# First-layer bias as a TensorE product, two ReLU operations per group, gates for all early groups: a spiking feed-forward kernel on one core

## The chip, the core and the metric

The kernel runs on one core of one Trainium2 chip. The metric is the device time of one execution in microseconds. Every row shown comes from one profiled execution on that core.

## The reference

Only the layer is shown that does the work; `x` is 32 x 256 x 256, `cond` 32 x 256, `W1` 256 x 1024, `W2` 1024 x 256, all fp32.

```python
rates = relu(x) * 0.001                      # 32 sequences, 256 steps, 256 channels
def step(voltage, rate_t):                   # scanned over the 256 steps
    spikes = voltage
    for _ in range(4):
        voltage = voltage + rate_t
        spikes = floor(voltage)
        voltage = voltage - spikes
    return voltage, spikes                   # the last substep's spikes
h = relu((spikes / 0.001) @ W1 + b1)
out = x + h @ W2 + b2
```

Spikes are rare. A token without a spike has the same output, `x` plus a constant "resting" row, and only tokens with a spike need the two products.

## The kernel before, in words

The 32 sequences are worked in 8 groups of four, 1024 tokens each, in a pipeline three groups deep that is written out by hand: each engine's block lists the stages in the order in which that engine runs them, and engines meet at semaphores. `g` is the group, `ahead(g, n, stage)` puts a stage of group g+n into the turn of group g. Every engine takes its own list strictly in order.

For one group: SyncE loads x (lines 201 to 210). TensorE transposes it into PSUM (`turn`, line 241) and ScalarE makes `rates` of it (`make_rates`, line 400), each rate written twice. VectorE runs eight scans (`scans`, line 529), which give running sums, and `make_third` (line 548). The spikes come from those in one of two ways. In groups 0 and 1, and in half 1 of group 7, VectorE compares in one operation (`make_spikes`, line 558). In the rest ScalarE makes two bf16 gates, `full` from the sums (`open_full`, line 410) and `room` from the third (`open_room`, line 418), and VectorE joins them (`join_gates`, line 568). `weigh` (TensorE, line 262) and `tell` (VectorE, line 542) find out whether some sum is in doubt; GpSimd's `make_sure` reads that and releases the count.

TensorE counts spikes per token (`count`, line 253); VectorE marks active tokens (line 575) and ranks them with TensorE (`rank`, lines 271 and 272, then `make_place`, line 584), and builds the one-hot `pick` (line 598). ScalarE brings the transposed spikes to SBUF (line 424), TensorE gathers the active tokens into 128 slots (`fill_slots`, lines 289 and 292), ScalarE copies them (`keep_slot_in`, line 435) and finds their rows (lines 428 and 431). The first layer has 8 blocks of 128 columns in two PSUM halves (`inner`, line 299; fp32, so two instructions for each 128-deep half of the product). After block 1 TensorE does `weigh` for the next group, so the rest of the layer waits for that group's last scan. ScalarE takes each block through a ReLU of its own with the scale 1/0.001 and a b1 column (`relu`, line 445). The second layer (`outer`, line 304) starts from a constant row, b2 less the resting row, laid by three bf16 products of a three-way split (`outer_bias`, line 308). The result is copied (`keep_rows`, line 442) and added to the output by GpSimd's indirect DMA (line 713). The output with resting rows is stored by SyncE after a GpSimd DMA has added them to x (`rest`, line 745).

Before the first group, TensorE transposes b1 (line 336), ScalarE makes the resting hidden layer and the b1 columns of it (lines 471 and 472), and TensorE computes the resting row (lines 344 to 347). GpSimd splits b2 in six steps (`bias_step`, lines 673 and 753 to 761), after it has issued the first two `rest` transfers; TensorE waits for it at line 356, just ahead of its loop over the groups:

```python
            pe.wait_ge(w1_loaded, 16)
            pe.wait_ge(bias_step, 6)
            for g in range(GROUPS):
```

## Time and profile before

| what | us |
|---|---|
| median of 3 runs | 152.95 |
| lowest and highest | 152.31, 155.59 |
| the profiled execution | 151.71 |
| its span, first to last instruction | 149.9 |
| VectorE busy | 120.1 |
| TensorE busy | 116.1 |
| ScalarE busy | 99.7 |
| GpSimd busy | 33.0 |

Times in a timeline are counted from the span's start, in us. PE is TensorE, PEld its weight loads, DVE VectorE, ACT ScalarE, POOL GpSimd; L529 is line 529. A timeline merges neighbours of one kind: "x3" are three instructions, and the time before the engine's name is that from the start of the first to the end of the last. Instructions of one engine overlap by their start-up, so the mean duration of one is a little longer than the pitch of a row of them. What stands in brackets is how long the engine had been idle before, and what released it. The clock column shows the granted clock of TensorE: 1.00 is 2.4 GHz and 0.50 is 1.2 GHz.

### The profile page before, as it was taken

The page shows a single profiled execution, that of the slowest core. Times are in us where ns is not written, and L with a number is a line of the kernel's source. Part 1 is how long each engine was busy: PE and PEld are TensorE (multiplying, and loading weights), DVE is VectorE, ACT ScalarE, POOL GpSimd, SP SyncE. Part 2 cuts the span into 40 slices and gives each one's busy share as a digit, 9 for nine tenths or more (in the row PEclk, how much of TensorE's full clock was granted, in tenths as well). Part 3 has the DMA queues.
Part 4 walks back from the last instruction along what each step waited for, and adds up shares of the span by engine and source line. Part 5 has one row for each costly group of instructions (what it writes and reads, how often), then busy time and mean ns, then how long its engine had stood idle before and what let it go on. Part 6 is the DMA issues. An engine that isn't in the chain of part 4 may idle for free.

```text
span 149.9 us, 2752 instructions
## 1 busy us (share of the span) xinstructions
PE 116.1 (77%) x1029; PEld 101.2 (68%) x1029; DVE 120.1 (80%) x167; ACT 99.7 (67%) x172; POOL 33.0 (22%) x44
## 2 busy tenths in 40 slices
PE   0757695505999599968995999599959979999900
PEld 0436474505988498858893988498849868889800
DVE  0599999998959997999999999997999999520000
ACT  3395507510398878899988998869889984554300
POOL 7000003980030403040304032303040313004040
PEclk9999959985799959999999999959999999999985
DMA  3999910899929993999499959995975496400101
GB/s 97 314 389 420 415 56 0 157 188 187 310 39 247 270 319 97 202 269 275 104 237 271 297 97 262 317 379 148 186 134 237 83 184 152 179 4 6 19 3 25
DMA packets 10247, 28.40 MB, mean 189 GB/s; under 512 B 1064, under 2 KB 3954, under 8 KB 10226
## 3 DMA queue, kind: packets, MB, share of 16 engines
q1 hardware_dynamic: 6832, 18.88, 35.1%
q0 software_dynamic: 3328, 9.21, 34.5%
q8 instruction: 13, 0.21, 0.5%
q14 instruction: 8, 0.07, 0.1%
q10 hardware_dynamic: 66, 0.04, 0.1%
HBM read 10.52 MB, written 9.44 MB: 133 GB/s over the span
## 4 chain that ended last, share of the span: by engine, by line
DVE 55%; PE 30%; issue 6%; ACT 3%; POOL 3%; POOLq 0%; DVEq 0%
DVE sums L529 36%; PE ps_h L299 15%; DVE third L548 8%; PE ps_y L304 5%; DVE spikes L568 3%; DVE pick L598 3%; PE ps_x L241 3%; PE ps_s L277 2%; DVE spikes L558 2%; PE ps_y L308 1%; ACT spikes_t L424 1%; PE ps_m L292 1%; POOL out_dram L713 1%; PE ps_m L253 1%; ACT room L418 1%
## 5 line engine op out<-in xcount | busy, mean ns | idle before, releaser
L529 DVE TENSOR_TENSOR_SCAN sums<-rates,v_scan 128x512 f32<-128x512 f32 x64 | 79.9, 1276 | 1.5 <-ACT rates L400 1.5
L299 PE MATMUL ps_h<-slot_in,w_sb 128*128 128x128 f32 x256 | 37.5, 308 | 8.9 <-issue 6.9
L299 PEld LDWEIGHTS ps_h<-slot_in,w_sb 128*128 128x128 f32 x256 | 34.7, 218 | 10.6 <-issue 6.8
L304 PE MATMUL ps_y<-w_sb,hid 128*128 128x256 f32 x144 | 36.6, 404 | 0.0
L400 ACT ACTIVATE rates<-ps_x 128x1024 f32<-128x1024 f32 x32 | 31.4, 1036 | 5.6 <-PE ps_x L241 5.6
L304 PEld LDWEIGHTS ps_y<-w_sb,hid 128*128 128x128 f32 x144 | 27.0, 198 | 5.3 <-issue 2.0
L445 ACT ACTIVATE hid<-ps_h,b_col 128x128 f32<-128x128 f32 x64 | 17.8, 370 | 17.0 <-PE ps_h L299 17.0
L713 POOL DMA_INDIRECT out_dram<-rows_out,row x8 | 14.1, 1764 | 48.6 <-issue 31.2
L745 POOL DMA_DIRECT2D x_sb<-resting x8 | 10.1, 1325 | 62.8 <-PE ps_x L241 41.9
L241 PE MATMUL ps_x<-ident,x_sb 128*128 128x128 f32 x128 | 20.4, 308 | 3.8 <-DMA x_sb<-in_x_dram 3.3
L241 PEld LDWEIGHTS ps_x<-ident,x_sb 128*128 128x128 f32 x128 | 16.2, 159 | 5.6 <-DMA x_sb<-in_x_dram 4.3
L548 DVE TENSOR_TENSOR third<-sums,rates 128x1024 f32<-128x1024 f32 x16 | 19.4, 1214 | 0.0
L424 ACT COPY spikes_t<-ps_s 128x1024 f16<-128x1024 f16 x16 | 15.7, 1056 | 1.2 <-PE ps_s L277 1.2
L410 ACT ACTIVATE full<-sums,just_under 128x1024 bf16<-128x1024 f32 x11 | 14.2, 1291 | 2.1 <-DVE sums L529 2.1
L418 ACT ACTIVATE room<-third,one_up 128x1024 bf16<-128x1024 f32 x11 | 12.7, 1150 | 1.0 <-DVE third L548 0.6
L292 PE MATMUL ps_m<-pick,spikes_t 128*128 128x128 f16 x128 | 8.4, 219 | 0.0
L277 PE MATMUL ps_s<-ident,spikes 128*128 128x128 f16 x128 | 8.4, 219 | 0.0
L262 PE MATMUL ps_s<-over,ones 128*1 128x8 f16 x8 | 1.3, 167 | 8.2 <-DVE over L536 8.2
L568 DVE TENSOR_TENSOR spikes<-full,room 128x1024 f16<-128x1024 bf16 x11 | 7.4, 671 | 0.0
L262 PEld LDWEIGHTS ps_s<-over,ones 128*1 128x1 f16 x8 | 0.6, 79 | 9.8 <-DVE over L536 9.6
L292 PEld LDWEIGHTS ps_m<-pick,spikes_t 128*128 128x128 f16 x128 | 7.2, 97 | 0.0
L277 PEld LDWEIGHTS ps_s<-ident,spikes 128*128 128x128 f16 x128 | 7.2, 97 | 0.0
(67 smaller groups left out, 72.1 us busy)
## 6 DMA issues: line engine op xcount, KB each, us to landing
x_sb<-resting POOLq DMA_DIRECT2D x8, 1024.0 KB, 11.7
out_dram<-x_sb SPq DMA_DIRECT2D x16, 512.0 KB, 9.0
...
out_dram<-rows_out,row POOLq DMA_INDIRECT x8, 6.3
...
b_sb<-in_L_ffn_b_dram ACTq DMA_DIRECT2D x1, 4.0 KB
```

What stands on the lines that cost most here:

```text
L241: mm = nc.tensor.transpose(ps_x[n % 2][:, t * P:(t + 1) * P], x_sb[:, k, q * PTILES + t, half * P:(half + 1) * P], ident[:])
L277: mm = nc.tensor.transpose(ps_s[q][:, t, half * P:(half + 1) * P], token_tile(k, half, q * PTILES + t), ident16[:])
L292: mm = nc.tensor.matmul(ps_in[:, half * SLOTS:(half + 1) * SLOTS], spikes_t[:, t, half * P:(half + 1) * P], onehot(t), start=(t == 0), sto ...
L299: mm = nc.tensor.matmul(ps_h[i // HALF_I][:, i % HALF_I], w1_sb[:, half, i * P:(i + 1) * P], slot_in[:, half * SLOTS:(half + 1) * SLOTS], ...
L304: return nc.tensor.matmul(ps_y[:], hid[:, i], w2_sb[:, i], start=False, stop=(i == IK - 1))
L400: nc.scalar.activation(rates[:, k % 2, half, q * PB:(q + 1) * PB].rearrange("p b (m t) c -> p (b m) t c", t=PTILES), ps_x[n % 2][:].rearra ...
L410: nc.scalar.activation(full[:, q].rearrange("p k b s -> p k (b s)"), sums[:, k % 2, :, lot, :, 1].rearrange("p k b s -> p k (b s)"), ACT.R ...
L424: nc.scalar.copy(spikes_t[:, q * PTILES:(q + 1) * PTILES], ps_s[q][:]).then_inc(spikes_t_ready, 1)
L445: return nc.scalar.activation(hid[:, i], ps_h[i // HALF_I][:, i % HALF_I], ACT.Relu, scale=PER_DT, bias=b1_col[:, i:i + 1])
L529: nc.vector.tensor_tensor_scan(out=sums[:, k % 2, half, b].rearrange("p s c -> p (s c)"), data0=r, data1=r, initial=v0_scan[:, half, bass. ...
L548: nc.vector.tensor_tensor(third[:, k % 2, :, lot].rearrange("p k b s -> p k (b s)"), sums[:, k % 2, :, lot, :, 0].rearrange("p k b s -> p ...
L713: return nc.gpsimd.indirect_dma_start(out_rows, bass.IndirectOffsetOnAxis(row_[:, 0:1], 0), rows, None, bounds_check=last_row, oob_is_err= ...
```

## The change

- Groups 0 and 1 get their spikes from the gates too; only half 1 of group 7 keeps the compare. ScalarE's and VectorE's lists at the start are written anew for that, and `count_extra` of group 0 moves behind its pick.
- b1 is no longer a column that ScalarE adds. GpSimd splits it into three bf16 parts, laid at partitions 0, 32 and 64 of `b1_parts`, and copies three pieces of the identity into `block_col`; ScalarE spreads that to `block_of`. One bf16 product of 96 rows and 512 columns per PSUM half then lays b1 into PSUM, and the first layer's products accumulate on it.
- The scale 1/0.001 moves from the ReLU to the copy of the slots. ReLU takes a PSUM half of 512 columns at once: two operations per group instead of eight, and `hid_ready` counts halves.
- The resting hidden layer is made the same way, from two b1 products and two ReLUs.
- The constant row of the second layer is one fp32 product of `bias_rows`; the split of b2 and the wait for it are gone.
- In groups 1 to 6 the copy of the slots stands ahead of `open_room`, the finding of the rows behind it.

```diff
--- before.py
+++ after.py
@@ -87,10 +88,11 @@
         w2_sb = sb("w2_sb", [P, IK, H])
         b1_sb = sb("b1_sb", [IK, P])
         bias_rows = sb("bias_rows", [2, H])
-        bias_left = sb("bias_left", [2, 2, H])
-        bias_parts = sb("bias_parts", [2, 3, H], BF16)
-        ones_bf = sb("ones_bf", [2, P], BF16)
-        b1_col = sb("b1_col", [P, IK])
+        b1_left = sb("b1_left", [IK, 2, P])
+        b1_mid = sb("b1_mid", [IK, P], BF16)
+        b1_parts = sb("b1_parts", [PARTS_K, P], BF16)
+        block_col = sb("block_col", [PARTS_K, IK], BF16)
+        block_of = sb("block_of", [PARTS_K, IK, SLOTS], BF16)
         resting = sb("resting", [P, PTILES, H])
         ident = sb("ident", [P, P])
         ident16 = sb("ident16", [P, P], FP16)
...
@@ -294,18 +295,23 @@
                                               start=(t == 0), stop=(t == TILES - 1))
                 return mm
 
+            def inner_bias(n):
+                return nc.tensor.matmul(ps_h[n][:].rearrange("p i s -> p (i s)"), b1_parts[:],
+                                        block_of[:, n * HALF_I:(n + 1) * HALF_I].rearrange("p i s -> p (i s)"),
+                                        start=True, stop=False)
+
             def inner(i, slot_in):
                 for half in range(HK):
                     mm = nc.tensor.matmul(ps_h[i // HALF_I][:, i % HALF_I], w1_sb[:, half, i * P:(i + 1) * P],
-                                          slot_in[:, half * SLOTS:(half + 1) * SLOTS], start=(half == 0), stop=(half == HK - 1))
+                                          slot_in[:, half * SLOTS:(half + 1) * SLOTS], start=False,
+                                          stop=(half == HK - 1 and i % HALF_I == HALF_I - 1))
                 return mm
 
             def outer(i):
                 return nc.tensor.matmul(ps_y[:], hid[:, i], w2_sb[:, i], start=False, stop=(i == IK - 1))
 
             def outer_bias():
-                for part in range(3):
-                    nc.tensor.matmul(ps_y[:], ones_bf[:], bias_parts[:, part], start=(part == 0), stop=False)
+                nc.tensor.matmul(ps_y[:], ones32[0:2], bias_rows[:], start=True, stop=False)
 
             def further_rounds(g, n):
                 with pe.If(n):
...
@@ -332,13 +340,17 @@
             mm.then_inc(cond_turned, 1)
             turn(0, 0, 0, [0])
             turn(0, 0, 0, [1])
-            pe.wait_ge(small_loaded, 16 * 2)
-            nc.tensor.transpose(ps_b1, b1_sb[:], ident[0:IK, 0:IK]).then_inc(small_turned, 1)
+            pe.wait_ge(b1_step, 7)
+            pe.wait_ge(block_step, 4)
+            for n in range(2):
+                nc.tensor.matmul(ps_h[n][:].rearrange("p i s -> p (i s)"), b1_parts[:],
+                                 block_of[:, n * HALF_I:(n + 1) * HALF_I].rearrange("p i s -> p (i s)"),
+                                 start=True, stop=True).then_inc(rest_pre_ready, 1)
             turn(1, 1, 0)
             weigh(0, 0, 0)
 
             pe.wait_ge(w2_loaded, 16)
-            pe.wait_ge(rest_hid_ready, 1)
+            pe.wait_ge(rest_hid_ready, 2)
             pe.wait_ge(small_loaded, 16 * 2)
             pe.wait_ge(bias_cleared, 1)
             nc.tensor.matmul(ps_y[:], ones32[0:2], bias_rows[:], start=True, stop=False)
...
@@ -353,11 +365,12 @@
             fill_slots(0, 0, 0)
             turn(2, 2, 0, [0])
             pe.wait_ge(w1_loaded, 16)
-            pe.wait_ge(bias_step, 6)
             for g in range(GROUPS):
                 it, k = divmod(g, RING)
                 pe.wait_ge(place_step, g * 3 + 3)
                 further_rounds(g, nc.tensor.value_load(extra[0:1, k % 2:k % 2 + 1], min_val=0, max_val=TILES))
+                for n in range(2):
+                    inner_bias(n)
                 pe.wait_ge(slot_in_ready, g + 1)
                 for i in range(IK):
                     mm = inner(i, slot_in)
...
@@ -371,7 +384,7 @@
                 if early:
                     outer_bias()
                 for i in range(early):
-                    pe.wait_ge(hid_ready, g * IK + i + 1)
+                    pe.wait_ge(hid_ready, g * 2 + i // HALF_I + 1)
                     outer(i)
                 ahead(g, 1, count)
                 ahead(g, 1, lambda g, k, it: turn_spikes(g, k, it, 0))
...
@@ -406,7 +419,8 @@
 
                 lot = slice(q * PB, (q + 1) * PB)
                 act.wait_ge(summed, g * LOTS + (q + 1) * (LOTS // PARTS))
-                act.wait_ge(spikes_made, (g - 1) * PARTS + q + 1)
+                if g:
+                    act.wait_ge(spikes_made, (g - 1) * PARTS + q + 1)
                 nc.scalar.activation(full[:, q].rearrange("p k b s -> p k (b s)"),
                                      sums[:, k % 2, :, lot, :, 1].rearrange("p k b s -> p k (b s)"),
                                      ACT.Relu, scale=GATE, bias=just_under[:]).then_inc(gate_ready, 1)
...
@@ -430,10 +444,16 @@
                 act.wait_ge(step, count)
                 nc.scalar.activation(row_[:], ps_row[:, 0:1], ACT.Identity, scale=-1.0, bias=row_near[:]).then_inc(ready, 1)
 
+            def keep_slots(g, k, it):
+                act.wait_ge(gathered, g + 1)
+                nc.scalar.activation(slot_in[:], ps_in, ACT.Copy, scale=PER_DT).then_inc(slot_in_ready, 1)
+
+            def keep_row(g, k, it):
+                find_row(row[k], g, row_ready, row_step, g + 1)
+
             def keep_slot_in(g, k, it):
-                act.wait_ge(gathered, g + 1)
-                nc.scalar.copy(slot_in[:], ps_in).then_inc(slot_in_ready, 1)
-                find_row(row[k], g, row_ready, row_step, g + 1)
+                keep_slots(g, k, it)
+                keep_row(g, k, it)
 
             def keep_rows(g, k, it):
                 act.wait_ge(y_ready, g + 2)
...
@@ -441,20 +461,19 @@
                     act.wait_ge(rows_stored[k % 2], g // 2 * 16)
                 nc.scalar.copy(rows_out[:, k % 2], ps_y[:]).then_inc(y_used, 1)
 
-            def relu(i):
-                return nc.scalar.activation(hid[:, i], ps_h[i // HALF_I][:, i % HALF_I], ACT.Relu, scale=PER_DT,
-                                            bias=b1_col[:, i:i + 1])
+            def relu(n):
+                return nc.scalar.activation(hid[:, n * HALF_I:(n + 1) * HALF_I], ps_h[n][:], ACT.Relu)
...
@@ -467,10 +486,18 @@
             act.dma_start(bias_rows[1:2], b2.rearrange("(a h) -> a h", a=1)).then_inc(small_loaded, 16)
             make_rates(0, 0, 0, [0])
             make_rates(0, 0, 0, [1])
-            act.wait_ge(small_turned, 1)
-            nc.scalar.activation(hid[:], ps_b1.unsqueeze(2).to_broadcast([P, IK, SLOTS]), ACT.Relu).then_inc(rest_hid_ready, 1)
-            nc.scalar.copy(b1_col[:], ps_b1).then_inc(b1_kept, 1)
-            make_rates(1, 1, 0)
+            act.wait_ge(block_step, 3)
+            nc.scalar.copy(block_of[:], block_col[:].unsqueeze(2).to_broadcast([PARTS_K, IK, SLOTS])).then_inc(block_step, 1)
+            for n in range(2):
+                act.wait_ge(rest_pre_ready, n + 1)
+                relu(n).then_inc(rest_hid_ready, 1)
+            act.wait_ge(gate_consts, 2)
+            open_full(0, 0, 0, 0)
+            make_rates(1, 1, 0, [0])
+            open_room(0, 0, 0, 0)
+            make_rates(1, 1, 0, [1])
+            open_full(0, 0, 0, 1)
+            open_room(0, 0, 0, 1)
 
             act.wait_ge(y_ready, 1)
             act.wait_ge(bias_cleared, 1)
...
@@ -479,20 +506,20 @@
             keep_spikes_t(0, 0, 0, 0)
             keep_spikes_t(0, 0, 0, 1)
             act.wait_ge(consts_made, CONSTS)
+            open_full(1, 1, 0, 0)
             keep_slot_in(0, 0, 0)
+            open_room(1, 1, 0, 0)
             make_rates(2, 2, 0, [0])
-            act.wait_ge(b1_kept, 1)
-            act.wait_ge(gate_consts, 2)
             for g in range(GROUPS):
                 it, k = divmod(g, RING)
                 act.wait_ge(place_step, g * 3 + 3)
                 further_rounds(g, nc.scalar.value_load(extra[0:1, k % 2:k % 2 + 1], min_val=0, max_val=TILES))
-                if 2 <= g + 1 < GROUPS - 1:
+                if g + 1 < GROUPS - 1:
                     ahead(g, 1, lambda g, k, it: open_full(g, k, it, 1))
                     ahead(g, 1, lambda g, k, it: open_room(g, k, it, 1))
-                for i in range(IK):
-                    act.wait_ge(pre_ready, g * 2 + i // HALF_I + 1)
-                    relu(i).then_inc(hid_ready, 1)
+                for n in range(2):
+                    act.wait_ge(pre_ready, g * 2 + n + 1)
+                    relu(n).then_inc(hid_ready, 1)
                 ahead(g, 2, lambda g, k, it: make_rates(g, k, it, [1]))
                 ahead(g, 1, lambda g, k, it: keep_spikes_t(g, k, it, 0))
                 ahead(g, 1, lambda g, k, it: keep_spikes_t(g, k, it, 1))
...
@@ -500,9 +527,11 @@
                     ahead(g, 1, keep_slot_in)
                 ahead(g, 2, lambda g, k, it: open_full(g, k, it, 0))
                 keep_rows(g, k, it)
+                if g < GROUPS - 2:
+                    ahead(g, 1, keep_slots)
                 ahead(g, 2, lambda g, k, it: open_room(g, k, it, 0))
                 if g < GROUPS - 2:
-                    ahead(g, 1, keep_slot_in)
+                    ahead(g, 1, keep_row)
                 ahead(g, 3, lambda g, k, it: make_rates(g, k, it, [0]))
 
         @block.vector
...
@@ -563,7 +592,7 @@
 
             def join_gates(g, k, it, q):
 
-                dve.wait_ge(gate_ready, 2 * ((g - 2) * PARTS + q + 1))
+                dve.wait_ge(gate_ready, 2 * (g * PARTS + q + 1))
                 lot = slice(q * PB, (q + 1) * PB)
                 nc.vector.tensor_tensor(spikes[:, k % 2, :, lot].rearrange("p k b s -> p k (b s)"),
                                         full[:, q].rearrange("p k b s -> p k (b s)"),
...
@@ -605,29 +634,29 @@
             scans(0, 0, 0, range(5, LOTS))
             reach_of(0, 0, 0)
             make_third(0, 0, 0, 1)
-            make_spikes(0, 0, 0, [0])
-            make_spikes(0, 0, 0, [1])
+            join_gates(0, 0, 0, 0)
             tell(0, 0, 0)
-            scans(1, 1, 0, range(0, 3))
+            scans(1, 1, 0, range(0, 2))
+            join_gates(0, 0, 0, 1)
+            scans(1, 1, 0, range(2, 4))
             mark_active(0, 0, 0)
             count_before(0, 0, 0)
-            scans(1, 1, 0, [3])
+            scans(1, 1, 0, [4])
             make_place(0, 0, 0)
-            count_extra(0, 0, 0)
             dve.wait_ge(slot_of_made, 1)
             make_pick(0, 0, 0)
-            scans(1, 1, 0, range(LOTS // 2, 5))
+            count_extra(0, 0, 0)
             make_third(1, 1, 0, 0)
-            scans(1, 1, 0, range(5, LOTS))
+            scans(1, 1, 0, [5, 6])
+            join_gates(1, 1, 0, 0)
+            scans(1, 1, 0, [7])
             reach_of(1, 1, 0)
             make_third(1, 1, 0, 1)
-            make_spikes(1, 1, 0, [0])
-            make_spikes(1, 1, 0, [1])
             tell(1, 1, 0)
             for g in range(GROUPS):
                 it, k = divmod(g, RING)
                 ahead(g, 2, lambda g, k, it: scans(g, k, it, [0]))
-                if 2 <= g + 1 < GROUPS - 1:
+                if g + 1 < GROUPS - 1:
                     ahead(g, 1, lambda g, k, it: join_gates(g, k, it, 1))
                 ahead(g, 2, lambda g, k, it: scans(g, k, it, [1, 2]))
                 ahead(g, 1, mark_active)
...
@@ -669,8 +698,28 @@
             nc.gpsimd.memset(just_under[:], 1.0 - GATE).then_inc(gate_consts, 1)
             nc.gpsimd.memset(one_up[:], GATE).then_inc(gate_consts, 1)
             pool.wait_ge(consts_made, CONSTS)
+            pool.wait_ge(gate_consts, 2)
+            for r in range(PARTS_K // 32):
+                if r:
+                    pool.wait_ge(block_step, r)
+                nc.gpsimd.tensor_copy(block_col[32 * r:32 * r + 32], ident16[32 * r:32 * r + 32, 32 * r:32 * r + IK]).then_inc(block_step, 1)
+            pool.wait_ge(block_step, 3)
+            nc.gpsimd.memset(b1_parts[:], 0.0).then_inc(b1_step, 1)
+            pool.wait_ge(small_loaded, 16 * 2)
+            pool.wait_ge(b1_step, 1)
+            nc.gpsimd.tensor_copy(b1_parts[0:IK], b1_sb[:]).then_inc(b1_step, 1)
+            pool.wait_ge(b1_step, 2)
+            nc.gpsimd.tensor_tensor(b1_left[:, 0], b1_sb[:], b1_parts[0:IK], ALU.subtract).then_inc(b1_step, 1)
+            pool.wait_ge(b1_step, 3)
+            nc.gpsimd.tensor_copy(b1_mid[:], b1_left[:, 0]).then_inc(b1_step, 1)
+            pool.wait_ge(b1_step, 4)
+            nc.gpsimd.tensor_copy(b1_parts[32:32 + IK], b1_mid[:]).then_inc(b1_step, 1)
+            pool.wait_ge(b1_step, 5)
+            nc.gpsimd.tensor_tensor(b1_left[:, 1], b1_left[:, 0], b1_mid[:], ALU.subtract).then_inc(b1_step, 1)
+            pool.wait_ge(b1_step, 6)
+            nc.gpsimd.tensor_copy(b1_parts[64:64 + IK], b1_left[:, 1]).then_inc(b1_step, 1)
+            pool.wait_ge(b1_step, 7)
             nc.gpsimd.tensor_copy(slot_of[:], slot_no[:]).then_inc(slot_of_made, 1)
-            nc.gpsimd.memset(ones_bf[:], 1.0).then_inc(bias_step, 1)
             pool.wait_ge(v0_ready, 5)
 
             def exact_steps(g, k):
...
@@ -750,15 +799,6 @@
             pool.wait_ge(y_used, 1)
             rest(0, 0, 0)
             rest(1, 1, 0)
-            nc.gpsimd.tensor_copy(bias_parts[:, 0], bias_rows[:]).then_inc(bias_step, 1)
-            pool.wait_ge(bias_step, 2)
...
-            nc.gpsimd.tensor_tensor(bias_left[:, 1], bias_left[:, 0], bias_parts[:, 1], ALU.subtract).then_inc(bias_step, 1)
-            pool.wait_ge(bias_step, 5)
```

## Rows read from the trace of the kernel before

**Rows 1.** The page's part 1: busy time, share of the span, instructions.

```profile
PE 116.1 (77%) x1029; PEld 101.2 (68%) x1029; DVE 120.1 (80%) x167; ACT 99.7 (67%) x172; POOL 33.0 (22%) x44
```

**Rows 2.** The chain that ended last: start us, us, what.

```profile
28.71 6.56 issue
...
37.45 3.71 PE ps_h L299 x24
...
44.71 0.69 DVE pick L598
...
74.82 0.69 DVE pick L598
...
89.24 0.69 DVE pick L598
...
104.93 0.69 DVE pick L598
```

**Rows 3.** Timeline of VectorE, 36 to 45: start, us, instruction; bracket: idle before, released by.

```profile
37.48 0.15 DVE L542 TENSOR_REDUCE unsure<-ps_s 1x1 int32<-1x8 f32 x1 [0.56 <-PE ps_s L262]
...
42.44 0.17 DVE L575 TENSOR_SCALAR active<-ps_m 128x8 f16<-128x8 f32 x1 [1.26 <-PE ps_m L253]
...
44.45 0.17 DVE L584 TENSOR_TENSOR place<-ps_m,active 128x16 f16<-128x16 f32 x1 [0.44 <-PE ps_m L272]
```

**Rows 4.** Timeline of GpSimd, 3 to 36.

```profile
3.58 0.29 POOL L672 CAST slot_of<-slot_no 128x128 f16<-128x128 f32 x1
...
26.64 1.17 POOL L753 CAST bias_parts<-bias_rows 2x256 bf16<-2x256 f32 x1
...
32.29 1.21 POOL L761 CAST bias_parts<-bias_left 2x256 bf16<-2x256 f32 x1
```

**Rows 5.** Timeline of VectorE at the start, 4 to 34.

```profile
6.20 5.98 DVE L529 TENSOR_TENSOR_SCAN sums<-rates,v_scan 128x512 f32<-128x512 f32 x5 [1.51 <-ACT rates L400]
...
18.10 2.35 DVE L558 SCALAR_TENSOR_TENSOR spikes<-sums,third 128x1024 f16<-128x1024 f32 x2
...
28.82 4.50 DVE L529 TENSOR_TENSOR_SCAN sums<-rates,v_scan 128x512 f32<-128x512 f32 x3
```

**Rows 6.** Timeline of ScalarE at the start, 0 to 46.

```profile
10.27 1.02 ACT L471 ACTIVATE hid<-ps_h 128x1024 f32<-128x1024 f32 x1
...
13.06 1.94 ACT L400 ACTIVATE rates<-ps_x 128x1024 f32<-128x1024 f32 x2 [1.72 <-PE ps_x L241]
```

**Rows 7.** Timeline of a steady group, 77 to 86, all engines.

```profile
77.33 1.05 PE L292 MATMUL ps_m<-pick,spikes_t 128*128 128x128 f16 x16
...
77.91 1.15 ACT L418 ACTIVATE room<-third,one_up 128x1024 bf16<-128x1024 f32 x1 [0.21 <-DVE third L548]
...
78.96 0.35 ACT L435 COPY slot_in<-ps_m 128x256 f32<-128x256 f32 x1
...
82.06 1.26 ACT L410 ACTIVATE full<-sums,just_under 128x1024 bf16<-128x1024 f32 x1 [0.46 <-DVE sums L529]
...
82.28 0.17 PE L262 MATMUL ps_s<-over,ones 128*1 128x8 f16 x1 [1.49 <-DVE over L536]
...
83.39 1.15 ACT L418 ACTIVATE room<-third,one_up 128x1024 bf16<-128x1024 f32 x1
...
84.57 0.69 DVE L568 TENSOR_TENSOR spikes<-full,room 128x1024 f16<-128x1024 bf16 x1
...
85.18 2.45 DVE L529 TENSOR_TENSOR_SCAN sums<-rates,v_scan 128x512 f32<-128x512 f32 x2
```

**Rows 8.** The chain that ended last, in the last two groups.

```profile
123.90 2.94 PE ps_h L299 x24
...
138.68 0.43 PE ps_y L308 x3
```

**Rows 9.** Windows: us, busy time of each engine, granted clock, DMA share, GB/s.

```profile
52.00:56.00 4.00, 3.83 (x20) 3.81 (x21) 4.00 (x6) 3.40 (x6) 0.00 (x0) 0.60 1.02 323
...
80.00:84.00 4.00, 2.51 (x23) 2.30 (x22) 3.97 (x7) 3.47 (x4) 0.53 (x1) 1.00 1.03 298
```

23 lines of the change are left out of this document (10 added, 13 removed).

## The prediction, made before the changed kernel had run

> **What bounds the kernel now.** I read the page's engine totals first, then the chain that ended last, then VectorE's waits in the stretch where that chain leaves it, then the timelines of the start and of one steady group, the end of the chain, and windows of the granted clock. VectorE is the busiest engine [rows 1], but 80% is a mean over three stages. In the steady stage it is simply full: from one pick (line 598) to the next takes 14.42 us (74.82 to 89.24) when nothing holds it, and 15.69 us (89.24 to 104.93) in a group in which TensorE ran at a lower granted clock; 44.71 to 74.82 is one of each [rows 2]. Ahead of the pick at 44.71 the chain runs through a 6.56 us gap of TensorE, 28.71 to 35.27, and then 3.71 us of 24 first-layer products [rows 2]. The gap begins at GpSimd: TensorE waits at line 356 for `bias_step`, the split of b2, which ends at 32.29 + 1.21 = 33.50 [rows 4]. Because all that stands behind that wait is late, VectorE stands still three times, 1.26 + 0.44 + 0.56 = 2.26 us [rows 3]. So a gain has to come from before 44.71, and its measure is when VectorE reaches that pick, the one of group 1.
>
> **Removed from VectorE's path.** (1) Groups 0 and 1 lose four compares and get four joins. Two compares took 2.35 us, 1.17 each [rows 5]; a join holds the next scan back by 85.18 - 84.57 = 0.61 [rows 7]: 4 x 0.56 = 2.2 us. (2) The split of b2 goes. While it ran, three scans took 4.50 us [rows 5]; two undisturbed ones took 2.45 [rows 7], so three take 3.65 and the loss is 0.85. The one elementwise operation beside it may have lost 0.2 more; I take 0.95. (3) The 2.26 us of waiting go if TensorE starts group 0's first layer when its input is there. It would: after the pick come the gather, 1.05, and the slot copy, 0.35 [rows 7], so the input is there some 2 us after group 0's pick, about 29. The only thing of that layer that VectorE waits for, the `weigh` of group 1 after two of eight blocks, can't be due before its own last scan of group 1, about 33. Between them lie the two b1 products and eight first-layer products, some 2 us. Together 5.4 us.
>
> **Added at the start, ScalarE.** Its queue gets `block_of` (the size of line 471's operation, 1.02 us, whose place it takes [rows 6]), two ReLUs, and the gates. From 10.27: block_of to 11.3; the two b1 products to 11.9 (2 x 512 columns; 16 products of 128 columns took 1.05 us [rows 7], so 0.52, or 1.05 at half the clock); two ReLUs at 0.57 each (on the line between 0.35 us for 256 columns [rows 7] and 1.02 for 1024) to 13.1, where group 1's rates began before (13.06 [rows 6]); then full 1.26, two rates 1.94, room 1.15, two rates 1.94, full 1.26, room 1.15 [rows 6, 7]: 21.8, some 0.2 earlier where neighbours overlap. VectorE began its compares at 18.10 [rows 5]; a join, the `tell` and two scans bring it to its second join at about 21.2. Gate and join nearly meet: 0 to 0.6 us of wait. Group 1's gates repeat the steady pattern, in which the last gate ends at 83.39 + 1.15 = 84.54 and the join starts at 84.57 [rows 7].
>
> **Added at the start, GpSimd.** The split of b1, six dependent steps behind three small copies, stands ahead of the b1 products. GpSimd was at line 672 at 3.58 [rows 4]; the copies and the clearing (at 0.2 to 0.3 us each, as line 672's 0.29) take it to about 5, and the scans begin at 6.20 [rows 5]. So two of the six steps fit before and four fall under scans. What a step costs there, b2's rows say: (33.50 - 26.64) / 5 = 1.37 us of GpSimd [rows 4], and about 0.3 us of the scan beside it (0.85 over three). The split then ends near 6.2 + 4 x 1.2 = 11, at 1.2 since these steps are half as long; that is just ahead of block_of's 11.3. VectorE loses 4 x 0.3 = 1.2 us; bounds 0 (none under scans) and 2.1 (all six and line 672's copy). With that it reaches its second join at 22.4 and finds the gate open. The Trainium skill, SBUF — State Buffer, section Who interferes with whom, says that a VectorE instruction with two SBUF inputs and a GpSimd instruction that reads SBUF block each other for the whole instruction. Taken at the steps' full durations that would be rival F; b2's rows speak against it, with 0.95 us lost over 6.86.
>
> **Steady groups.** Eight ReLUs of a group become two. Nothing on the path waits for them, since TensorE has transposes and counts ahead of the first outer product: 0, and if that cover were gone, at most the 0.2 us by which half a bank comes later than a block. The b1 products (0.52) stand ahead of the wait in which TensorE idles 1.49 us for VectorE's last scan [rows 7]: hidden; without that cover 7 x 0.52 = 3.6. One fp32 constant row in place of three bf16 products (0.43 [rows 8]) costs 0 to 0.2 more, beside scans. The slot copy moves ahead of `open_room`, so ScalarE now waits for the gather, to 77.33 + 1.05 = 78.38, with room (77.91) queued behind it; room and the rates after it come about 0.6 later. Slack ahead of the next full is 0.46 [rows 7], so 0.1 us reaches the join: 5 x 0.1 = 0.5 lost, bounds 0 and 1.
>
> **Clock.** In two steady groups the granted clock fell to the lower level, 1.2 GHz (0.60 as a mean over 52 to 56), after TensorE had idled at this wait; in another group with the same wait, 80 to 84, it stayed at 2.4 [rows 9]. A fall costs 15.69 - 14.42 = 1.27 us [rows 2]. The b1 products fill a third of the idle time. I take one of the two falls away, 1.3 us gained; bounds 2.5 gained (none left) and 1.3 lost (a third).
>
> **End.** In the last group the first layer follows the outer products at once, so the b1 products lie bare, 0.5 us, and the constant row adds up to 0.2 to its 0.43 [rows 8]. I take 0.6 lost; bounds 0.5 and 1.2 (half clock).
>
> **Sum.** 5.4 - 1.2 - 0.5 + 1.3 - 0.6 = 4.4 us. The profiled execution took 151.71 us (149.9 of span and 1.8 around it): 147.3. It lies 1.2 under the median of the runs shown and 0.6 under their lowest, so I move the forecast up by a third of the former, to 147.7.
>
> **Rivals.**
> A, the forecast: 147.7, by its own bounds 145.3 to 149.3.
> B, the split of b1 is late. TensorE takes its queue in order, so behind its wait for `b1_step` stand group 1's transposes, and behind these ScalarE's rates and gates. If b1 lands so late that all six steps fall under scans, the split ends at 6.2 + 6 x 1.37 = 14.4 and ScalarE's queue shifts by 3.1: its gate opens at 24.7, 2.3 us after VectorE comes to it. With 0.9 more lost on scans 3.2 us go: 150.9, about no change. For it: in the trace nobody needs b1 before line 336, so its landing isn't seen. Against: it is small and asked for early.
> C, TensorE is cold in group 0. It idles ahead of group 0's pick, and if the low clock then covers the 24 products behind `weigh`, they take 3.71 us [rows 2] and not 2.94 [rows 8], and the waits of 1.26 and 0.44 come back in part: 0.8 to 1.7, taken as 1.2: 148.9. About the same price if ScalarE loses on entering group 0 what TensorE lost between 33.50 and 35.27 [rows 2, 4].
> D, slower: ScalarE's wait for the gather becomes the steady bound. Its place is `keep_slots` ahead of `open_room`; all beyond the 0.46 us of slack goes to VectorE's join, five times. A gather 0.9 us later than in the trace takes the whole gain, and one 1.5 us later makes the kernel 2% slower, 155. Against it: the gather follows VectorE's own pick by TensorE work that hardly grows.
> E, the gap has another cause than the split (weights or code reach TensorE late) and stays: (1) and (2) give 3.15, less 1.2, 0.5 and 0.6: 151.3. Against: the gap ends 1.8 us after the split and not before.
> F, the steps of b1 block VectorE for their whole time: 4 x 1.37 = 5.5 us lost in place of 1.2: 152.0.
>
> **How the numbers follow.** A 0.55, B 0.12, C 0.19, D 0.05, E 0.06, F 0.03. A and C lie over 2% below the median (under 149.9), nearly always; B, E and F are no change, D is slower. That gives 0.72 faster, 0.22 within 2%, 0.06 slower; 2% is about what a measurement of this kernel can tell from no change, as its runs spread from 152.31 to 155.59. The range from 145.3 to 150.4 holds A, C and a part of B.
>
> **What would show it.** Group 1's pick near 40.5; no gap of TensorE over 3 us between 28 and 36; no wait of VectorE at lines 542, 575 and 584 in group 1; the split over by 11.5, and group 0's scans longer by 1.2 us in sum; steady picks 14.5 us apart; one slow stretch or none; the way from the last pick to the end 0.6 longer. A wait of VectorE on `gate_ready` over 0.6 us, at the start (B) or in each group (D), would make it wrong, and so would a gap that stays (E).

## The result and the profile after

The changed kernel takes 147.25 us (median of 4 runs, 146.27 to 148.25), the kernel before 153.31 (median of 4, 152.31 to 155.59). The ratio is 0.9626, with a 95% interval from 0.9526 to 0.9726: faster. The forecast was 147.7. A ratio leaves out executions over 1.5% above the fastest one of the same kernel; those of the kernel before spread from 148.55 to 155.78 over all comparisons, so below the medians stand beside the ratios. The profiled execution took 147.58 us, with a span of 145.9, 4.0 less than before.

The page of the kernel after, its totals (answering to [rows 1]) and the granted clock in 40 slices:

```profile
PE 118.3 (81%) x1038; PEld 100.5 (69%) x1038; DVE 117.3 (80%) x167; ACT 100.3 (69%) x133; POOL 32.7 (22%) x48
...
PEclk9999999999999999999999999999999999999995
```

The totals hardly tell the two kernels apart, and VectorE is still 80% busy. The clock line does: no slice but the last is below 9. The chain of the kernel after, its picks and its end (answering to [rows 2] and [rows 8]):

```profile
28.44 0.69 DVE pick L627
...
41.71 0.69 DVE pick L627
...
56.33 0.69 DVE pick L627
...
85.32 0.69 DVE pick L627
...
97.12 0.47 issue
...
100.29 0.69 DVE pick L627
...
119.66 2.68 PE ps_h L305 x24
...
130.88 0.43 PE ps_h L299 x2
...
134.89 0.62 PE ps_y L314 x2
```

This chain runs through TensorE at group 6's pick. Here is that pick in VectorE's timeline of the kernel after, then in the chain of the kernel before:

```profile
114.83 0.69 DVE L627 TENSOR_TENSOR pick<-slot_of,place 128x1024 f16<-128x1024 f16 x1
```

```profile
119.35 0.69 DVE pick L598
```

So the 4.0 us split into three stretches:

| stretch | before | after | difference |
|---|---|---|---|
| start to group 1's pick | 44.71 | 41.71 | -3.00 |
| group 1's to group 6's pick, five groups | 74.64 | 73.12 | -1.52 |
| group 6's pick to the end of the span | 30.55 | 31.07 | +0.52 |

The start, VectorE in the timeline of the kernel after:

```profile
6.25 6.11 DVE L558 TENSOR_TENSOR_SCAN sums<-rates,v_scan 128x512 f32<-128x512 f32 x5 [1.57 <-ACT rates L413]
...
22.29 0.69 DVE L597 TENSOR_TENSOR spikes<-full,room 128x1024 f16<-128x1024 bf16 x1 [0.84 <-ACT room L432]
22.90 2.45 DVE L558 TENSOR_TENSOR_SCAN sums<-rates,v_scan 128x512 f32<-128x512 f32 x2
26.65 0.17 DVE L604 TENSOR_SCALAR active<-ps_m 128x8 f16<-128x8 f32 x1 [1.30 <-PE ps_m L254]
```

Group 1's three waits [rows 3] are gone, but two new ones stand in group 0: 0.84 us for a gate, and 1.30 for the count. Why they are there, TensorE's and ScalarE's timelines tell; first a row of TensorE before, then TensorE after, then ScalarE after:

```profile
17.91 5.41 PE L304 MATMUL ps_y<-w_sb,hid 128*128 128x256 f32 x16
```

```profile
8.46 1.97 PE L242 MATMUL ps_x<-ident,x_sb 128*128 128x128 f32 x8 [1.88 <-DMA x_sb<-in_x_dram]
...
19.66 6.57 PE L311 MATMUL ps_y<-w_sb,hid 128*128 128x256 f32 x16
26.07 0.54 PE L254 MATMUL ps_m<-ones,spikes 128*128 128x1 f16 x16
...
31.79 0.61 PE L299 MATMUL ps_h<-block_of,b_parts 96*128 96x512 bf16 x2 [0.24 <-issue]
```

```profile
9.61 1.94 ACT L413 ACTIVATE rates<-ps_x 128x1024 f32<-128x1024 f32 x2 [1.98 <-PE ps_x L242]
11.44 1.04 ACT L490 COPY block_of<-block_col 96x1024 bf16<-96x1024 bf16 x1
...
21.08 1.17 ACT L432 ACTIVATE room<-third,one_up 128x1024 bf16<-128x1024 f32 x1
```

The 16 products of the resting row stand ahead of the count in TensorE's queue. They begin 1.75 us later than before (19.66 against 17.91). Group 1's transposes ahead of them wait for ScalarE, which now makes gates between its rates, and whose queue is itself late in this execution: the second half of group 0's x reached TensorE at 8.46, so those rates began at 9.61 and not at 8.30 as in the trace before. The constant row ahead of the 16 products took 1.22 us in place of 0.67. And the products take 0.41 us each. The granted clock of those stretches, in the windows of the kernel after (the columns of [rows 9]: length, then busy time of PE, PEld, DVE, ACT, POOL, clock, DMA share, GB/s):

```profile
19.00:26.00 7.00, 7.00 (x18) 5.09 (x18) 5.51 (x7) 3.26 (x4) 0.00 (x0) 1.00 0.02 9
...
52.00:56.00 4.00, 3.77 (x49) 3.11 (x49) 3.95 (x6) 3.75 (x5) 1.25 (x1) 1.00 1.01 343
80.00:84.00 4.00, 4.00 (x57) 3.85 (x55) 3.97 (x7) 3.48 (x6) 1.24 (x1) 1.00 0.66 216
```

52 to 56 stood at 0.60 before [rows 9]; now it and 80 to 84 are at 2.4 GHz. The 6.56 us gap of TensorE [rows 2] is gone: group 0's first layer begins at 31.79, right behind the slot copy.

### The profile page after: what moved, and what is told of

It reads as the page before. It is cut to its first block, busy times and chain, and to the rows that moved or that the text cites. A ratio compares the mean times of both kernels' runs of the same rounds, so it can differ in the third digit from the quotient of the medians.

```text
span 145.9 us, 2739 instructions
## 1 busy us (share of the span) xinstructions
PE 118.3 (81%) x1038; PEld 100.5 (69%) x1038; DVE 117.3 (80%) x167; ACT 100.3 (69%) x133; POOL 32.7 (22%) x48
## 4 chain that ended last, share of the span: by engine, by line
DVE 46%; PE 37%; ACT 6%; DMA 4%; issue 2%; POOL 1%; SPq 1%; POOLq 0%; DVEq 0%
DVE sums L558 29%; PE ps_y L311 12%; PE ps_h L305 11%; DVE third L577 7%; DMA x_sb<-in_x_dram 4%; DVE spikes L597 4%; PE ps_x L242 4%; DVE pick L627 3%; PE ps_s L278 2%; PE ps_y L314 2%; ACT rates L413 2%; PE ps_m L254 2%; ACT spikes_t L438 1%; PE ps_m L293 1%; POOL out_dram L762 1%
## 5 line engine op out<-in xcount | busy, mean ns | idle before, releaser
L311 PE MATMUL ps_y<-w_sb,hid 128*128 128x256 f32 x144 | 37.7, 414 | 0.0
L311 PEld LDWEIGHTS ps_y<-w_sb,hid 128*128 128x128 f32 x144 | 27.9, 204 | 6.9 <-issue 3.3
L305 PE MATMUL ps_h<-slot_in,w_sb 128*128 128x128 f32 x256 | 31.9, 278 | 0.1
L305 PEld LDWEIGHTS ps_h<-slot_in,w_sb 128*128 128x128 f32 x256 | 30.5, 192 | 1.5
L424 ACT ACTIVATE full<-sums,just_under 128x1024 bf16<-128x1024 f32 x15 | 19.1, 1271 | 0.1
L432 ACT ACTIVATE room<-third,one_up 128x1024 bf16<-128x1024 f32 x15 | 17.3, 1152 | 0.1
L465 ACT ACTIVATE hid<-ps_h 128x512 f32<-128x512 f32 x18 | 10.7, 598 | 8.5 <-PE ps_h L305 7.8
L462 ACT COPY rows_out<-ps_y 128x256 f32<-128x256 f32 x8 | 3.0, 372 | 12.4 <-PE ps_y L311 12.4
L597 DVE TENSOR_TENSOR spikes<-full,room 128x1024 f16<-128x1024 bf16 x15 | 10.3, 684 | 0.9 <-ACT room L432 0.8
L449 ACT ACTIVATE slot_in<-ps_m 128x256 f32<-128x256 f32 x8 | 3.1, 383 | 6.0 <-PE ps_m L293 6.0
```

The source lines that it names most:

```text
L305: mm = nc.tensor.matmul(ps_h[i // HALF_I][:, i % HALF_I], w1_sb[:, half, i * P:(i + 1) * P], slot_in[:, half * SLOTS:(half + 1) * SLOTS], ...
L311: return nc.tensor.matmul(ps_y[:], hid[:, i], w2_sb[:, i], start=False, stop=(i == IK - 1))
L424: nc.scalar.activation(full[:, q].rearrange("p k b s -> p k (b s)"), sums[:, k % 2, :, lot, :, 1].rearrange("p k b s -> p k (b s)"), ACT.R ...
L432: nc.scalar.activation(room[:, q].rearrange("p k b s -> p k (b s)"), third[:, k % 2, :, lot].rearrange("p k b s -> p k (b s)"), ACT.Relu, ...
L597: nc.vector.tensor_tensor(spikes[:, k % 2, :, lot].rearrange("p k b s -> p k (b s)"), full[:, q].rearrange("p k b s -> p k (b s)"), room[: ...
```

## The experiments

Each is compared with executions of the kernel before on the same chip. Kernels 2, 4, 5, 6, 8 and 9 change the kernel after, 1 and 3 the kernel before; 7, 10 and 11 build on experiment 5.

**1. The kernel before without the split of b2.** The constant row is one fp32 product, as in the change; nothing else is changed.

```diff
-                for part in range(3):
-                    nc.tensor.matmul(ps_y[:], ones_bf[:], bias_parts[:, part], start=(part == 0), stop=False)
+                nc.tensor.matmul(ps_y[:], ones32[0:2], bias_rows[:], start=True, stop=False)
...
-            pe.wait_ge(bias_step, 6)
...
```

> The kernel before with one edit: the constant row of the second layer is one fp32 product, and the split of b2 with the wait for it is gone. Theory (the gap of TensorE is that wait): no TensorE gap over 2 us behind group 0's gather, VectorE without the waits of 0.56, 1.26 and 0.44 us, group 1's pick near 41.6 instead of 44.71, the time 3 us under the kernel before, about 150.3, and with the clock falls left as they are. Rival (weights or code reach TensorE late): the gap stays, at most 1 us is gained from the undisturbed scans, 152.3.

Median 149.44 us (148.77 to 150.13) against 153.15; the ratio 0.9929 (0.9784 to 1.0074) leaves it open whether it is faster. The trace doesn't; TensorE's timeline of this kernel:

```profile
30.67 1.16 PE L299 MATMUL ps_h<-slot_in,w_sb 128*128 128x128 f32 x8 [0.26 <-issue]
34.12 0.17 PE L262 MATMUL ps_s<-over,ones 128*1 128x8 f16 x1 [2.29 <-DVE over L534]
```

The gap is gone, so it was the wait for the split (rival E falls). Group 1's pick comes at 42.68, 2.03 earlier than in [rows 2]: 0.95 + 2.26 = 3.2 by the prediction, less 1.23 that VectorE now waits for group 0's count, here too behind a resting row of 6.44 us. Three falls of the clock remain.

**2. The changed kernel with compares in groups 0 and 1**, as in the kernel before.

```diff
-            open_full(0, 0, 0, 0)
-            make_rates(1, 1, 0, [0])
-            open_room(0, 0, 0, 0)
-            make_rates(1, 1, 0, [1])
-            open_full(0, 0, 0, 1)
-            open_room(0, 0, 0, 1)
+            make_rates(1, 1, 0)
...
-            join_gates(0, 0, 0, 0)
+            make_spikes(0, 0, 0, [0])
+            make_spikes(0, 0, 0, [1])
```

> The changed kernel with the compares of groups 0 and 1 put back in place of gates and joins, ScalarE's and VectorE's lists at the start as before. As predicted (four joins are worth 2.2 us on VectorE): 2.2 us slower than the changed kernel, about 149.4. Rival, from the trace after: in group 0 VectorE waits 1.30 us for the count behind the resting row and 0.84 for the last gate, and without gates ScalarE's rates, TensorE's transposes and the resting row come earlier; then group 1's pick comes at about 41.1 to 41.7 as with the gates, and the time is within 0.6 us of the changed kernel.

147.32 us (146.82 to 148.07): the median is that with joins. VectorE doesn't wait in groups 0 and 1, the resting row takes 3.72 us, and this is group 1's pick:

```profile
41.24 0.69 DVE L620 TENSOR_TENSOR pick<-slot_of,place 128x1024 f16<-128x1024 f16 x1
```

It is no later than the changed kernel's, 41.71. So between these two executions the joins, one of the two largest terms of the forecast, bring nothing. Experiment 8 has an execution in which they do.

**3. The kernel before with idle products** ahead of the wait in which TensorE idles in every group.

```diff
+                for n in range(2):
+                    nc.tensor.matmul(ps_h[n][:].rearrange("p i s -> p (i s)"), ones[:],
+                                     pick[:, n * HALF_I:(n + 1) * HALF_I].rearrange("p t s -> p (t s)"),
+                                     start=True, stop=True)
                 pe.wait_ge(slot_in_ready, g + 1)
```

> The kernel before with two products of 512 columns per group added ahead of the wait for the slots, into the PSUM halves that the first layer then overwrites. It does nothing else of the change. Theory (work in TensorE's idle stretch keeps the clock up): one or both falls of the granted clock in the steady groups go, 1.3 to 2.5 us, less 0.5 at the end: 151.3 to 152.5, and a mean granted clock over 0.95. Rival (the falls went because the whole run shifted in time): falls stay as frequent, 153.8.

Median 150.97 us (147.41 to 151.8) against 153.15. Its windows, one in group 0 and one in the steady stage:

```profile
33.00:37.00 4.00, 4.00 (x19) 3.61 (x20) 3.96 (x6) 0.00 (x0) 0.00 (x0) 0.57 1.03 203
52.00:56.00 4.00, 4.00 (x55) 3.62 (x54) 3.97 (x7) 4.00 (x12) 1.28 (x1) 1.00 0.56 174
```

The steady falls are gone: all picks from group 1 on stand 14.42 us apart. The fall behind the gap in group 0 stays. The mean clock of all four executions is 0.966 to 0.968; the kernel before stood at 0.920 to 0.948 beside them. The medians differ by 2.2, near the 2.5 of two falls; but the four lie 4 us apart at the same mean clock, so the size is rough. Part of that spread may be the gap itself: in the profiled one the resting row took 3.72 us, the split of b2 began at 25.03 and not at 26.64 [rows 4], TensorE's idle time ahead of the first layer was 2.62 us, and of VectorE's waits in group 1 only one of 0.18 us was left. So what the gap costs changes from one execution to another too.

**4. The changed kernel without the two b1 products of a group.** b1 is missing from the active tokens.

```diff
-                for n in range(2):
-                    inner_bias(n)
...
```

> The changed kernel without the two b1 products per group (b1 is then missing from the active tokens). Theory: their 0.43 us is hidden in all groups but the last, so 0.45 us is saved at the end; but one or both clock falls return, 1.3 to 2.5 us: 148.1 to 149.4. Rival (the falls don't hang on these products): 146.8.

149.54 us (148.26 to 150.38), 2.2 more than experiment 2 on the same chip. Windows:

```profile
65.00:69.00 4.00, 4.00 (x23) 4.00 (x23) 4.00 (x6) 2.35 (x3) 0.00 (x0) 0.57 0.97 332
109.00:113.00 4.00, 3.54 (x17) 3.53 (x18) 3.97 (x7) 3.25 (x4) 0.00 (x0) 0.58 0.65 217
```

Two steady groups fall to the lower level again and take 15.88 and 15.89 us. Taking work away makes the kernel slower: its lowest time, 148.26, lies just above the changed kernel's highest, and the b1 products hold the clock up where TensorE would idle. The profiled execution has a third fall, in group 0's turn; experiment 6 has one there with the products in place, so that one isn't shown to hang on them.

**5. The changed kernel with idle products at the start**: 20 after group 0's transposes, 12 between those of group 1, of 128 columns each, into a PSUM tile that is still free.

```diff
+            keep_warm(20)
...
-            turn(1, 1, 0)
+            turn(1, 1, 0, [0])
+            keep_warm(12)
+            turn(1, 1, 0, [1])
```

> The changed kernel with 32 idle products of 128 columns that keep TensorE at work at the start, 20 ahead of its wait for b1 and 12 between the two halves of group 1's transposes. Theory (the resting row holds up group 0's count because TensorE works it at the lower clock, 0.41 us a product against 0.23 later): the 16 products take 3.7 to 5 us instead of 6.5, VectorE's wait of 1.30 us for the count goes, group 1's pick comes at 40.4 instead of 41.7, 146.0. Rival (the row is late because it starts late, at 18.5, behind ScalarE's gates and rates): the wait stays over 0.8 us and the time at 147.2.

145.62 us (145.25 to 145.99), ratio to before 0.9516 (0.9456 to 0.9577). TensorE's and VectorE's timelines:

```profile
18.64 3.72 PE L311 MATMUL ps_y<-w_sb,hid 128*128 128x256 f32 x16
```

```profile
22.27 0.69 DVE L605 TENSOR_TENSOR spikes<-full,room 128x1024 f16<-128x1024 bf16 x1 [0.70 <-ACT room L440]
...
31.86 0.69 DVE L605 TENSOR_TENSOR spikes<-full,room 128x1024 f16<-128x1024 bf16 x1 [0.61 <-ACT room L440]
```

The resting row now takes 0.23 us a product and the wait for the count is gone. The waits for gates stay (0.70), with a second one in group 1 (0.61). Steady picks are 14.42 apart.

**6. The slots copied behind `open_room` again**, in the changed kernel:

```diff
-                if g < GROUPS - 2:
-                    ahead(g, 1, keep_slots)
...
-                    ahead(g, 1, keep_row)
+                    ahead(g, 1, keep_slot_in)
```

> The changed kernel with the copy of the slots behind `open_room` again, as before. As predicted (the wait for the gather puts about 0.1 us per group on VectorE's join): the steady picks come 0.1 us closer on the mean, 0.3 to 0.5 us in all, 146.8. Rival, from the picks after (14.62, 14.55, 14.44, 14.97, 14.54 us apart): what is over 14.42 comes from TensorE's count and rank, not from this, and nothing changes.

147.41 us (146.90 to 147.92), no change in the time. All steady picks are 14.42 apart; so they are in experiment 5, with the copy ahead. In the kernel after, three of the five groups show what the copy's place ahead of the gate can cost; ScalarE's gate behind the slot copy, then VectorE's join:

```profile
60.57 1.14 ACT L432 ACTIVATE room<-third,one_up 128x1024 bf16<-128x1024 f32 x1
```

```profile
61.74 0.69 DVE L597 TENSOR_TENSOR spikes<-full,room 128x1024 f16<-128x1024 bf16 x1
```

The gate ends at 61.71 and the join starts 5.41 us behind the pick, not 5.35 as in this experiment (57.52 to 62.87); with the group's second join that makes 0.13 us. The groups of experiments 2, 4 and 9 that take 14.54 us show the same. So that place costs 0.12 or 0.13 us in some groups, too little to show in these times. In its group 0 the clock fell at 35 to 38.5, and group 1's pick came at 43.10.

**7. Experiment 5 with eight ReLUs of 128 columns.**

```diff
-                for n in range(2):
-                    act.wait_ge(pre_ready, g * 2 + n + 1)
-                    relu(n).then_inc(hid_ready, 1)
+                for i in range(IK):
+                    act.wait_ge(pre_ready, g * 2 + i // HALF_I + 1)
+                    nc.scalar.activation(hid[:, i], ps_h[i // HALF_I][:, i % HALF_I], ACT.Relu).then_inc(hid_ready, 1)
```

> The changed kernel with the idle products of e5, and the first layer's ReLU again in eight operations of 128 columns per group. As predicted (nothing on the path waits for them): ScalarE 1 us busier per group, picks 14.42 apart, the time that of e5, 145.6 within 0.4. Rival (the longer ReLUs delay rates and the spikes' copies until the gather is late): picks 0.1 to 0.3 further apart, 146.5.

144.99 us (144.18 and 145.80): six ScalarE operations fewer per group show no worth beside experiment 5's 145.62, as forecast.

**8. The constant row of the second layer ahead of the wait for `weigh`**, alone and on top of experiment 5.

```diff
+                    if i == 1:
+                        pe.wait_ge(y_used, g + 1)
+                        outer_bias()
                     if i == (5 if g == GROUPS - 2 else 1):
                         ahead(g, 1, weigh)
...
```

> The changed kernel with the constant row laid ahead of the wait for VectorE's last scan, where TensorE idles over 1 us, and not behind it. Theory (the fp32 row, 0.62 us against 0.43 before, stands between the count and the rank and makes TensorE's way after the scan the longer one in some groups): picks no more than 14.45 apart but for 0.1, 0.6 to 1 us gained, 146.5; at the end nothing changes. Rival (the late groups are late by another stall of TensorE's, the 0.23 and 0.47 us in the middle of the count): no change but for the groups without one, 147.1.

> The changed kernel with the idle products of e5 and the constant row ahead of the wait of e8. Theory (both edits take away a different wait): no wait of VectorE for count or rank from group 0 to 6, picks 14.42 apart, group 7's count 0.5 us earlier, as in e8 (its wait there was 0.65 and not 1.13): 145.0. Rival (moving work out of the later stretch leaves TensorE idle there and a clock fall comes back, as one did in e8): 145.6 to 146.5 and a wider spread.

Alone 146.22 us (144.49 and 147.96), with experiment 5 145.42 (144.54 to 146.32). Both kernels have an execution under the lowest without the edit (146.27 and 145.25), but the ranges overlap. Group 7's wait for the count shrinks from 1.12 to 0.65 in the first, but one group in each takes 15.1 us under a new fall of the clock. So the edit's worth stays open.

The profiled execution of the first, 144.49 us, shows more, since its start up to group 0's pick is that of the changed kernel. TensorE's timeline, then VectorE's:

```profile
7.11 2.10 PE L242 MATMUL ps_x<-ident,x_sb 128*128 128x128 f32 x8 [0.19 <-DMA x_sb<-in_x_dram]
...
18.60 5.26 PE L311 MATMUL ps_y<-w_sb,hid 128*128 128x256 f32 x16
```

```profile
21.31 0.65 DVE L595 TENSOR_TENSOR spikes<-full,room 128x1024 f16<-128x1024 bf16 x1
...
24.28 0.17 DVE L602 TENSOR_SCALAR active<-ps_m 128x8 f16<-128x8 f32 x1
...
39.33 0.69 DVE L625 TENSOR_TENSOR pick<-slot_of,place 128x1024 f16<-128x1024 f16 x1
```

Neither of the two new waits is there. Four profiled executions have this same start:

| execution of | x's second half in TensorE, us | second gate opens | resting row | VectorE waits for gate, count | group 0's pick |
|---|---|---|---|---|---|
| the kernel after | 8.46 | 22.25 | 19.66, 6.57 long | 0.84, 1.30 | 28.44 |
| experiment 4 | 8.43 | 22.26 | 19.65, 5.98 long | 0.71, 0.70 | 27.84 |
| experiment 6 | 7.84 | 21.65 | 19.05, 6.75 long | 0.34, 1.47 | 28.01 |
| experiment 8 | 7.11 | 21.01 | 18.60, 5.26 long | none | 26.06 |

The gate opens later by nearly as much as x lands later; the wait for the count goes by when the resting row begins and how slow it is. With both early, group 1's pick is at 39.33, 1.9 us ahead of the 41.24 with compares: nearly the 2.2 of the forecast. It follows group 0's by 13.27 us, as in the kernel after, so the edit has no part in that. With compares the start doesn't hang on x in this way: experiment 3 got x's second half at 8.38 and made group 0's pick at 25.82, against 25.74 in the trace before. No experiment sets when x lands, so this rests on the four executions.

**9. Compares in group 0, gates from group 1 on.**

```diff
-            join_gates(0, 0, 0, 0)
+            make_spikes(0, 0, 0, [0])
+            make_spikes(0, 0, 0, [1])
```

> The changed kernel with compares in group 0 and gates only from group 1 on. Theory (in group 0 the joins' gain is taken back, because the gates delay ScalarE's rates and with them TensorE's resting row, on which the count waits; in group 1 a join really saves 0.57 us twice): no wait of VectorE in group 0, group 1's pick at about 40.1 against 41.7 with gates in both and 41.2 with compares in both, 145.9 to 146.2. Rival (the joins of group 1 are taken back as well, by ScalarE's queue behind the resting row): 41.2, 147.0.

150.18 us (148.28 to 151.22); its lowest lies above the highest of either pure form (148.25 and 148.07). The profiled execution took 150.56 us at a mean clock of 0.951; the fastest ran at 0.980, so not every one holds a fall as long as this. A window of group 0's turn, then TensorE and VectorE in it:

```profile
35.00:43.00 8.00, 6.70 (x49) 6.69 (x50) 4.36 (x6) 3.17 (x5) 0.05 (x1) 0.57 0.83 220
```

```profile
36.30 5.06 PE L305 MATMUL ps_h<-slot_in,w_sb 128*128 128x128 f32 x22 [1.71 <-issue]
```

```profile
43.06 0.17 DVE L599 TENSOR_SCALAR active<-ps_m 128x8 f16<-128x8 f32 x1 [3.70 <-PE ps_m L254]
```

This is rival C in the flesh: TensorE idled, its clock fell to the lower level, 22 products took 5.06 us, and VectorE waited 3.70 for the count behind them. Group 1's pick came at 45.52, nearly 4 us after the changed kernel's; C had been priced at 1.2.

**10. Experiments 2 and 5 together**: compares in groups 0 and 1, and idle products at the start.

```diff
+            keep_warm(20)
...
-            join_gates(1, 1, 0, 0)
...
+            make_spikes(1, 1, 0, [0])
+            make_spikes(1, 1, 0, [1])
```

> The changed kernel with compares in groups 0 and 1 and the idle products of e5. It tells what the four joins are worth once the resting row isn't late. As predicted: 2.2 us slower than e5, 147.8. Theory now (with gates VectorE waits 0.70 and 0.61 us for ScalarE's last gate, and the joins keep only what is left of 2.2 after that and after the b1 products' way): 0.3 to 0.9 us slower than e5, 146.2.

147.86 us (146.13 to 148.07). Up to group 1's pick (41.46 against 40.97 in experiment 5) the joins are worth 0.5 us, with experiment 5's waits for late gates in it. The rest of the difference between the two profiled executions is a fall of the clock at 40 to 43.5, in a group that takes 15.78 us.

**11. Experiment 5 with four idle GpSimd operations behind each of groups 1 to 4**, one kind and size per group.

```diff
+                for n in range(4):
+                    if g == 1:
+                        nc.gpsimd.tensor_copy(idle_row[:, n], bias_rows[:])
...
+                    if g == 3:
+                        nc.gpsimd.tensor_tensor(idle_sub[:, n], bias_rows[:], bias_rows[:], ALU.subtract)
```

> The changed kernel with the idle products of e5 and four idle GpSimd operations under VectorE's scans in each of four groups: 2x256 copies to bf16 in group 1 (the size of b2's split), 8x128 copies in group 2 (that of b1's), 2x256 fp32 subtractions in group 3, 8x128 ones in group 4. It measures what a step under a scan costs VectorE. As predicted (0.3 us per step whatever its size): four times 1.2 us, 149.2 to 150.4. Rival (only the longer steps cost, as b1's two steps and the slot copy cost 0.2 together): the picks after groups 1 and 3 come some 1.2 us late, those after 2 and 4 at most 0.3, 148.5.

One execution, 150.19 us. From the start of one join to that of the scan behind the next, VectorE takes 5.06 us undisturbed (46.35 to 51.41). GpSimd's timeline, then VectorE's beside the third kind:

```profile
60.56 4.01 POOL L826 CAST idle_row<-bias_rows 2x256 bf16<-2x256 f32 x4
...
76.76 2.57 POOL L828 CAST idle_blk<-b_sb 8x128 bf16<-8x128 f32 x4
...
91.43 5.94 POOL L830 TENSOR_TENSOR idle_sub<-bias_rows 2x256 f32<-2x256 f32 x4
...
107.67 3.99 POOL L832 TENSOR_TENSOR idle_blk_sub<-b_sb 8x128 f32<-8x128 f32 x4
```

```profile
92.23 1.62 DVE L570 TENSOR_TENSOR_SCAN sums<-rates,v_scan 128x512 f32<-128x512 f32 x1
```

| four operations beside it | VectorE's stretch | lost per operation |
|---|---|---|
| cast 2x256 (b2's) | 60.82 to 66.15 = 5.33 | 0.07 |
| cast 8x128 (b1's) | 77.05 to 82.23 = 5.18 | 0.03 |
| fp32 subtraction 2x256 (b2's) | 91.64 to 97.85 = 6.21 | 0.29 |
| fp32 subtraction 8x128 (b1's) | 107.97 to 113.26 = 5.29 | 0.06 |

The price hangs on kind and size. b2's split, three casts and two subtractions, comes to 3 x 0.07 + 2 x 0.29 = 0.79, and 0.85 was read from its scans. b1's operations are the cheap ones. The loss isn't the scans' alone: the second join beside the third kind took 1.03 us and not 0.69. The resting row took 5.41 us here in spite of the idle products, so they don't keep it fast in every execution.

## Why the prediction was right, and where it was not

The total was right (147.25 against 147.7), but partly by luck, because errors cancelled:

| step of the sum | forecast | in the traces |
|---|---|---|
| (1) four joins for four compares | -2.2 | -2.2 of work |
| new waits of VectorE in group 0 | 0, at most 0.6 | +0.84 and +1.30 |
| (2) the split of b2 beside scans | -0.95 | -0.95, gone with the split |
| (3) group 1's waits of VectorE | -2.26 | -2.26, all gone |
| the split of b1 under scans | +1.2 | +0.13 |
| steady groups | +0.5 | +1.0 |
| clock | -1.3 | -2.54 |
| end | +0.6 | +0.52 |
| sum | -4.4 | -4.2; the span says -4.0 |

**What held.** The cause of the gap and what hung on it: experiment 1 takes the split alone away, and the gap goes. No wait in group 1, no late b1 (B), no bound by ScalarE's wait for the gather (D). The end: the two b1 products lie bare with 0.43 us, and the constant row takes 0.62 against 0.43 [rows 8]: 0.43 + 0.19 = 0.62, of which 0.52 arrived at the end.

**Step (1) came back as waits, for which the forecast had at most 0.6 us.** A join does hold the scans back by only 0.61 (22.29 to 22.90). But "gate and join nearly meet" left no room for VectorE to be faster or for ScalarE to be later. The forecast had VectorE at its second join at 22.4; it came at 22.29 - 0.84 = 21.45, since b1 cost it hardly anything, and the gate opened at 22.25. That time hangs on when x lands, which the forecast took from one trace: ScalarE's rates of group 0 began at 8.30 there and at 9.61 here. And the wait for the count wasn't in the sum at all: I followed ScalarE's queue and not TensorE's, where the resting row's 16 products, begun 1.75 us later and at 0.41 us each, stand ahead of that count. Experiment 8's execution, with x early, has neither wait, and its pick of group 1 at 39.33 is 5.4 us ahead of the 44.71 before: there the whole 5.4 us of steps (1) to (3) arrived. So the term is right as work, and what is left of it as a gain runs from nothing to 1.9 us, by the execution. Experiment 5 takes the slow products away and with them the 1.30; what is left of the joins' 2.2 after waits of 0.70 and 0.61 is about 0.9, of which experiment 10 shows 0.5.

**The split of b1 was mis-sized.** The five scans lost 6.11 - 5.98 = 0.13 us and not 1.2 [rows 5]. GpSimd's timeline of the kernel after, the split's first step, its last two, and the slot numbers' copy behind it:

```profile
4.77 0.28 POOL L710 CAST b_parts<-b_sb 8x128 bf16<-8x128 f32 x1
...
6.33 1.43 POOL L718 TENSOR_TENSOR b_left<-b_left,b_mid 8x128 f32<-8x128 f32 x1
7.81 1.10 POOL L720 CAST b_parts<-b_left 8x128 bf16<-8x128 f32 x1
8.98 1.12 POOL L722 CAST slot_of<-slot_no 128x128 f16<-128x128 f32 x1
```

Two errors add up. Four steps, not two, were done before the scans began at 6.25, so two steps and that copy ran beside them, and the split ended at 8.91 and not at 11. And I took b2's mean loss per step for b1's: by experiment 11 a subtraction and a cast of b1's size cost 0.06 and 0.03. GpSimd waits long (1.43 us for one subtraction), VectorE hardly at all, so rival F falls too. The section that the prediction cites from the Trainium skill, SBUF — State Buffer, Who interferes with whom, calls the shared ports an exclusive lock and says that issue order decides which engine blocks. These runs show 0.03 to 0.29 us of loss per operation on VectorE's side, beside operations of 0.64 to 1.5 us, so it was mostly GpSimd that waited.

**The clock gave twice the forecast.** Both steady falls went, and experiments 3 and 4 show the cause from both sides: idle products in the kernel before take them away, and the changed kernel without its b1 products has two again.

**The steady loss was right in its path, but came to 1.0 us and not 0.5.** ScalarE did come to wait for the gather, and its slack went, as the steady group of the kernel after shows:

```profile
74.64 0.38 ACT L449 ACTIVATE slot_in<-ps_m 128x256 f32<-128x256 f32 x1 [0.72 <-PE ps_m L293]
...
78.21 1.27 ACT L424 ACTIVATE full<-sums,just_under 128x1024 bf16<-128x1024 f32 x1
```

In three of the five groups the gate behind it then opens just as the join is due, and 0.12 or 0.13 us go (experiment 6), near the forecast's 0.1; in experiment 5, with the same order, none does. Of the 1.0 us that the five groups of this execution lost, 0.55 fall in the group from 85.32 to 100.29, in which TensorE also stood still for 0.47 us in the middle of the count with nothing to wait for ("issue" at 97.12 in the chain above), and 0.20 in the first, with a stop of 0.23. Such stops weren't in the sum, and why they come stays open.

**The rivals.** B's path, ScalarE's queue late and its gate behind VectorE, did happen, with x late in place of b1 and at 0.84 us in place of 2.3. C didn't happen in the profiled execution of the changed kernel, but experiment 9 shows that it is near: 4 us, not 1.2, once TensorE is cold for a whole turn. Several variants differ by where such a fall lands (group 0's turn in experiments 1, 4, 6 and 9, group 1's in 10).
